# Another order of rows, and their sources loaded earlier, in a pairwise-interaction kernel

### Which function is being tuned?

```python
# emb_inputs (2048, 16, 256), weight (120, 256, 256), bias (120, 256), float32
row_idx, col_idx = np.triu_indices(16, k=1)
p = emb_inputs[:, row_idx]
q = emb_inputs[:, col_idx]
out = jnp.einsum('bpe,pef->bpf', p, weight) * q + bias     # (2048, 120, 256)
```

### Which lines change?

The order of the rows is changed. In the first pass the rows of 5, 6, 1 and 3 pairs become rows of 5, 1, 3 and 6 pairs; in the second the rows of 5, 6, 3 and 1 become 5, 3, 6 and 1. The field loads, the turns in which sources are rounded and the turns of the Strassen sums are set anew. The kernel before loads the source of its second row third at the start (after the first source and fields 3 and 8) and rounds it in turn 1; after the change the second source is field 3, rounded in turn 2. The source of the seventh row was loaded and rounded in turn 15; after the change the source of the sixth row, the same field, is loaded in turn 12 and rounded in turn 13, and that of the seventh is loaded in turn 13 and rounded in turn 16. In the last turn a Strassen pair is also finished, as the row before now ends with one.

```diff
--- before.py
+++ after.py
@@ -52,12 +52,12 @@
 PLAIN_TURN = (False, 2)
 ROW_PLANS = (
     (0, 1, (3, 8, 6, 4, 7), (PLAIN_TURN, PLAIN_TURN, (True, 1), (True, 1))),
-    (0, 0, (3, 8, 4, 6, 7, 5), ((True, 1), (True, 1), (True, 1), (True, 1))),
     (0, 3, (4,), (PLAIN_TURN,)),
     (0, 2, (3, 8, 4), (PLAIN_TURN, PLAIN_TURN, PLAIN_TURN)),
+    (0, 0, (3, 8, 4, 6, 7, 5), ((True, 1), (True, 1), (True, 1), (True, 1))),
     (1, 1, (3, 8, 4, 6, 7), ((True, 1), (True, 1), (True, 2))),
+    (1, 2, (3, 8, 4), (PLAIN_TURN, PLAIN_TURN, PLAIN_TURN)),
     (1, 0, (3, 8, 4, 6, 7, 5), ((True, 1), (True, 1), (True, 1), (True, 1))),
-    (1, 2, (3, 8, 4), (PLAIN_TURN, PLAIN_TURN, PLAIN_TURN)),
     (1, 3, (4,), (PLAIN_TURN,)),
 )
 ROWS = len(ROW_PLANS)
@@ -71,10 +71,10 @@
 
 
 FIELD_LOADS = (
-    (0, 3, 1, None), (0, 8, 2, None), (0, 0, 3, None), (0, 4, 4, None), (0, 6, 5, None),
-    (0, 7, 6, 1), (0, 5, 0, 4), (0, 2, 3, 5), (1, 1, 7, 6),
-    (1, 3, 6, 8), (1, 8, 5, 8), (1, 0, 3, 9), (1, 4, 0, 9), (1, 6, 1, 10), (1, 7, 2, 11),
-    (1, 5, 4, 13), (1, 2, 7, 15),
+    (0, 3, 1, None), (0, 8, 2, None), (0, 6, 3, None), (0, 4, 4, None), (0, 7, 5, None),
+    (0, 2, 6, 1), (0, 0, 0, 3), (1, 1, 6, 6), (0, 5, 7, 7), (1, 3, 0, 8),
+    (1, 8, 1, 10), (1, 4, 2, 10), (1, 6, 4, 11), (1, 2, 5, 12), (1, 7, 3, 12),
+    (1, 0, 6, 13), (1, 5, 7, 16),
 )
 PLACES = 8
 LEAD_WEIGHTS = 4
@@ -213,8 +213,8 @@
 
 
 
-ROUND_LEFT = {0: 2, 1: 3, 2: 0, 3: 1, 4: 2, 5: 3, 6: 1}
-SUM_LEFT = {0: (1, 0), 3: (1, 1), 4: (1, 0)}
+ROUND_LEFT = {0: 1, 1: 0, 2: 1, 3: 3, 4: 1, 5: 1, 6: 2}
+SUM_LEFT = {2: (1, 1), 3: (1, 1), 5: (1, 1)}
 
 
 def rounds_next(turn):
@@ -538,10 +538,15 @@
 
             def last_plain(turn):
 
-                pe.wait_ge(s_multiplied, 4 * len(STRASSEN))
-                if turn.k == 0:
-                    pe.wait_ge(x_lo_ready, TILES * (turn.row + 1))
+                b = turn.b
+                product_3(b)
+                pe.wait_ge(x_lo_ready, TILES * (turn.row + 1))
+                pe.wait_ge(s_multiplied, 4 * (len(STRASSEN) - 1))
                 for k, (half, piece) in enumerate(LAST_PIECES):
+                    if k == 1:
+                        product_4(b)
+                    if k == len(LAST_PIECES) - 1:
+                        pe.wait_ge(s_multiplied, 4 * len(STRASSEN))
                     pe.wait_ge(w_lo_ready, half.count + 1)
                     pe.wait_ge(multiplied, half.before.count + 1)
                     for c in range(CHUNKS):
@@ -852,8 +857,9 @@
                         round_row(turn.row + 1, 0)
                     if a is None and not splits_next(turn):
                         round_row(turn.row + 1, 1)
-                if not early and turn is not TURNS[-1]:
-                    add_plain_bias(turn.halves[0])
+                if not early:
+                    if turn is not TURNS[-1]:
+                        add_plain_bias(turn.halves[0])
                     if b:
                         add_c1_bias(b, turn.prior.h_c1)
                 if b:
```

### Where does the old version spend its time?

How to read it: one execution, slowest core, us unless ns; L and a number is a source line. 1 busy time by engine, 2 the same in 40 slices (tenths; PEclk the granted TensorE clock), 3 DMA queues, 4 the chain that set the end, 5 groups by cost and what they waited for, 6 DMA issues and landing times.

```text
span 192.7 us, 3252 instructions; the slowest of 8 cores (191.0 to 192.7 us)
## 1 busy us (share of the span) xinstructions
PE 168.8 (88%) x698; PEld 133.1 (69%) x698; DVE 135.1 (70%) x166; ACT 133.8 (69%) x224; POOL 97.0 (50%) x155
## 2 busy tenths in 40 slices
PE   6597837978979999999998998999719999998992
PEld 4375616766868888868865877887517888886882
DVE  1276706699997875685996899998724885859253
ACT  3435378259999786777767977399196687497463
POOL 0115617838668764213296998845618354224110
PEclk9999995899999999999999999999966999999999
DMA  4999999994999999999999999999964555556546
GB/s 68 270 265 321 333 360 321 374 339 173 209 267 316 316 290 418 234 293 338 322 334 325 327 337 374 386 327 286 378 278 165 218 218 218 219 214 244 202 175 260
DMA packets 14563, 54.49 MB, mean 283 GB/s; under 512 B 1744, under 2 KB 2000, under 8 KB 12496
## 3 DMA queue, kind: packets, MB, share of 16 engines
q1 hardware_dynamic: 11232, 38.82, 58.0%
q10 hardware_dynamic: 3312, 15.47, 26.2%
HBM read 22.82 MB, written 31.46 MB: 282 GB/s over the span
## 4 chain that ended last, share of the span: by engine, by line
PE 42%; DMA 20%; issue 11%; DVE 10%; ACT 8%; SPq 4%; POOL 2%; ACTq 1%; DVEq 0%; POOLq 0%
DMA fields<-xt 20%; PE parts L557 18%; PE sums L533 14%; PE parts L533 7%; DVE staged L1008 2%; ACT staged L750 2%; DVE t_raw L971 2%; DVE staged L1012 2%; DVE x_split L958 1%; PE parts L549 1%; ACT x_split L720 1%; SPq L430 1%; SPq L452 1%; DVE t_split L964 1%; SPq L434 1%
## 5 line engine op out<-in xcount | busy, mean ns | idle before, releaser
L533 PE MATMUL sums<-x_split,w_plain 128*128 128x512 f32 x264 | 67.4, 398 | 0.3 <-DVE staged L1008 0.3
L533 PEld LDWEIGHTS sums<-x_split,w_plain 128*128 128x128 f32 x264 | 50.9, 193 | 11.7 <-issue 0.7
L557 PE MATMUL parts<-t_split,w_strassen 128*128 128x512 f32 x156 | 45.0, 410 | 13.0 <-ACT parts L736 10.2
L873 POOL TENSOR_TENSOR w_plain<-raw,w_plain 128x256 fp32r<-128x256 f32 x34 | 28.9, 849 | 50.2 <-ACT w_plain L679 50.1
L750 ACT ACTIVATE staged<-staged,biases 128x1024 f32<-128x1024 f32 x32 | 36.7, 1151 | 19.4 <-DVE staged L1008 19.4
L557 PEld LDWEIGHTS parts<-t_split,w_strassen 128*128 128x128 f32 x156 | 29.5, 195 | 23.2 <-issue 17.7
L1012 DVE TENSOR_TENSOR staged<-parts,fields 128x512 f32<-128x512 f32 x52 | 34.6, 684 | 3.5 <-DMA fields<-xt 1.6
L1008 DVE TENSOR_TENSOR staged<-sums,fields 128x1024 f32<-128x1024 f32 x23 | 28.0, 1219 | 10.2 <-PE sums L533 10.0
L557 PE MATMUL parts<-x_split,w_strassen 128*128 128x512 f32 x117 | 31.8, 396 | 0.5 <-DVE staged L1008 0.5
L557 PEld LDWEIGHTS parts<-x_split,w_strassen 128*128 128x128 f32 x117 | 22.2, 191 | 5.8 <-issue 1.2
L533 PE MATMUL parts<-x_split,w_plain 128*128 128x512 f32 x96 | 23.4, 392 | 2.6 <-DVE staged L1008 1.2
(11 more groups left out here) (42 smaller groups left out, 170.6 us busy)
## 6 DMA issues: line engine op xcount, KB each, us to landing
out<-staged SPq DMA_DIRECT2D x58, 512.0 KB, 12.4
fields<-xt ACTq DMA_DIRECT2D x12, 1024.0 KB, 13.5
fields<-xt SPq DMA_DIRECT2D x4, 1024.0 KB, 20.5
raw<-wt ACTq DMA_DIRECT2D x11, 256.0 KB, 7.8
fields<-xt SPq DMA_DIRECT2D x4, 256.0 KB, 7.8
fields<-xt SPq DMA_DIRECT2D x2, 512.0 KB, 9.6
raw<-wt SPq DMA_DIRECT2D x4, 256.0 KB, 16.6
out<-staged SPq DMA_DIRECT2D x3, 256.0 KB, 2.7
```

The costliest lines, as they stand in the source:

```text
L533: mm = pe.matmul(bank, w_plain[:, w, m, PLAIN_BLOCK[m][c]], x_split[:, turn.row % 2, x, c, tile(t)], start=(c == 0 and w == HI and x == HI ...
L557: mm = pe.matmul(parts[:, bank], w_strassen[:, w, weights], samples(x), start=(opens and w == HI and x == HI), stop=(closes and w == LO), ...
L873: nc.gpsimd.tensor_tensor(w_plain[:, LO, half.m], raw_of(half.unit)[:, half.m::2], w_plain[:, HI, half.m].bitcast(F32), ALU.subtract).then ...
```

### How long did it take before?

| | |
|---|---|
| time, median of 3 | 194.17 us (194.03 to 201.99) |
| the profiled execution's own time | 194.22 us |
| its span | 192.7 us on the slowest core, 191.0 to 192.7 over the cores |
| PE, weight loads | 168.8 us (88%), 133.1 us (69%) |
| DVE, ACT, POOL | 135.1 us (70%), 133.8 us (69%), 97.0 us (50%) |
| HBM | 22.82 MB read, 31.46 MB written, 282 GB/s |
| 1 MB field loads issued by ACT | 12, median 13.5 us from issue to landing |
| 1 MB field loads issued by SyncE | 4, median 20.5 us |

### What did the forecast say?

TensorE was taken to bound the kernel, busy for 168.8 of 192.7 us. From 194.2 us, less 6.8 and 5 for the two gaps, plus 1 for new waits and 0.3 for stores, came 183.7 us, range 179.5 to 188.5 us.

### Did it help?

The edit saved 5.6% of the run time.

The new kernel takes 183.49 us (median of 4 runs, 182.91 to 183.85) against 194.35 us for the kernel before (median of its 4 runs beside it). The ratio is 0.9443, with a 95% interval of 0.9409 to 0.9478. The profiled execution took 183.85 us, and its cores span 178.8 to 182.3 us, where they spanned 191.0 to 192.7 us before. Some executions in the later sets of runs had a lowered TensorE clock on part or all of the cores, so there the spans of single cores are compared by the clock that each was granted.

What follows compares the result with a forecast made beforehand.

Steps and rivals of the forecast that it cites:

- the first hole: TensorE idle 4.20 us near 25 us, behind ACT's wait for the second row's source; 6.2 us with low clock, counted as 5.
- The second hole: TensorE idle 4.83 us at 138.84 us, behind ACT's wait for a late-loaded row source; closing it should give back 6.8 us.
- The low clock behind a hole: After each TensorE gap the granted clock stays lower for a few microseconds, costing about 2 us more per gap.
- 1 us of new waits at the changed rows: New row changes fall among full ACT and DVE turns, which was put at 1 us of added waits.
- The end: Last turn: the Strassen half moves 9 matmuls and adds none; two more stores near the end may cost 0.3 us.
- The way to the other side: DMA truly limits the first 140 us, TensorE's lead is lost, a new gap opens: 191 to 193 us; within 2% 0.05.

### Why was the prediction right in its time and wrong on the first hole?

The forecast was 183.7 us with a range of 179.5 to 188.5 us, faster by over 2%; 183.49 us was measured against 194.35 us. The main cause of the gain is that two holes of TensorE are closed. Each is a wait that an engine hands on because it works in program order: the second is made by one load that landed late, the first by late loads and by work of DVE that stood ahead of what TensorE needed. On cores at full clock, on one chip, the kernel before spans 192.1 us; with only the load of one row source moved from turn 15 to turn 13, in exchange with another load, it spans 186.6 us; and the whole change spans 180.8 us.

**The second hole, near 139 us: the mechanism was right, the size too large.** It was put at 6.8 us, 4.8 us of idle TensorE and 2.0 us of low clock behind it. Swapping two loads, and nothing else, gave 5.5 us. ACT's wait of 3.9 us for the field was gone and TensorE's wait for the copy behind it fell from 4.8 to 0.9 us. The 4.8 us were read from the slowest core; the eight cores of the kernel before have 3.0 to 4.9 us there, median 4.4 us. With that median, the 2.0 us of low clock and the 0.9 us that are left, an estimate is 4.4 + 2.0 - 0.9 = 5.5 us, as measured. The new row order of the second pass and the new last turn have no share in it: with the old ones kept and the new first pass, the cores at full clock span 179.9 us against 180.4 us.

**The low clock behind a hole: right.** Before, with TensorE idle from 138.7 to 143.5 us, the granted clock was 0.50, the lower of the two levels of 1.2 and 2.4 GHz, from 141 to 147 us, and six matmuls took 2.18 us, where they had taken 1.52 us. On the slowest core of the new kernel it is 1.00 in each stretch of 10 us from 30 to 180 us. The Trainium skill says the same ("TensorE: Matmul & The Clock Gate", "What's actually happening"): an idle TensorE is gated down to 1.2 GHz and a busy one goes back to 2.4 GHz. The trace agrees.

**The first hole, near 25 us: the failed step.** The prediction said that the 4.2 us of idle TensorE and 2.0 us of low clock came from ACT's wait for the source of the second row, with the landing of the last field as a brake of about 1 us on what would come back. The size, 5 us, was nearly right: the old first pass put back into the new kernel costs 5.8 us. The cause was not. The 4.2 us were those of the slowest core; on the other seven TensorE stood 0.6 to 3.2 us for that copy, and then 0.9 to 2.4 us near 34 us for a sum that DVE makes. With only ACT's wait taken away TensorE did 113 to 123 matmuls by 45 us, as before (117 to 122): DVE waited 3.7 us for field 6, which came last, and POOL 3.4 us for weights. With the new order of the field loads besides, it did 134 or 135 on cores at full clock, against 139 to 151 in the new kernel. So the early source and the load order are about half, and only together.

The other half comes with the row order and the rounding turns that go with it. In the traces it is mostly DVE: with the old rows DVE subtracts the source of the second row and forms its Strassen sums, 1.5 and 2.1 us, ahead of the sum that TensorE needs, and TensorE waits 2.4 us for it on six of eight cores even with early source and new load order. In the new kernel the second row is one plain pair, which has no Strassen sums and is subtracted later, and no core has that wait. The raw weights of the second Strassen pair come about 1 us sooner too (median 24.8 us in place of 25.8 us). How the half divides between these two is read from the traces and was not tried: no kernel ran with the old rows and this work of DVE put behind the sum.

**1 us of new waits at the changed rows: not found in the sum.** On two of the four full-clock cores of a further profile of the new kernel TensorE waits 1.35 and 1.75 us for DVE at 115 to 116 us. But all its waits behind 50 us add up to 2.6 to 4.4 us a core, where they are 4.0 to 4.1 us before with the second hole left out.

**The end: too small.** The last turn's two further stores were put at 0.3 us. From the end of ACT's last operation to the end of the span there are 3.0 to 4.7 us over the eight cores, median 3.7 us, where there were 2.2 to 3.4 us, median 2.5 us. The chain that ended last, new kernel:

```profile
177.10 0.51 ACT staged L872
```

and the page's row for the last stores:

```profile
out<-staged SPq DMA_DIRECT2D x3, 256.0 KB, 4.3
```

On the slowest core these are 182.3 - 177.6 = 4.7 us. Before they were 192.7 - 190.3 = 2.4 us, and such a store landed after 2.7 us. With the old last turn and the old rows of the second pass the median core is 0.5 us shorter, so not all of this is lost in the span.

**The way to the other side, a lead of TensorE lost again to a full DMA, did not come.** DMA is as full as before up to 140 us, and TensorE still kept its lead (498 matmuls by 130 us on core 0, against 471). It did show when the start was mended and the late load left: on one core at full clock the lead of 15 matmuls at 130 us was gone at 150 us, in a second hole of 6.3 us; on the other most of it was left.

**That the sum came so close is in part luck.** The second hole was put 1.3 us too high, the first 0.8 us too low, and the 1.3 us for new waits and the end came to 0.5 us or less.

### What carries over to other kernels?

An engine that works in program order turns a load that lands late into a wait for all behind it, so look at which engine stands in front of the idle one and how long ahead its load was issued; here one swapped line of the load table, which issued the load two turns sooner than its 10.6 us of notice, gave 5.5 us. At a start where several loads race, the wait that shows is only the first of a row of equal ones: ask, for each field and each weight, when it lands and when it is first needed, and what an engine does for the next row ahead of what is needed now, before one wait is priced at its full length. Read more cores than the slowest: it had the longest wait for ACT here and not the wait for DVE that seven others show. A lead gained early is kept only if no late load stands further on.

### What did the runs show of the hardware?

**A third level of the clock, held to the end, and in some executions on single pairs of cores.** In the first timing all eight cores ran at a mean granted clock of 0.97 to 1.00 with the new kernel, in all four executions. On another chip the same kernel was lowered to 0.81 on cores 0 to 3 in the profiled execution and not on cores 4 to 7. Its stretches of 42 to 86 and 86 to 130 us on cores 3 and 4 (length, busy us of PE, PEld, DVE, ACT, POOL with instructions, then granted clock, DMA share, GB/s):

```profile
42.00:86.00 44.00, 42.59 (x176) 33.82 (x177) 37.12 (x43) 34.45 (x57) 26.86 (x40) 0.96 1.01 324
86.00:130.00 44.00, 43.95 (x168) 36.22 (x167) 31.79 (x42) 31.54 (x54) 22.30 (x40) 0.81 0.99 341
...
42.00:86.00 44.00, 42.53 (x182) 33.41 (x182) 37.35 (x43) 34.50 (x58) 27.58 (x42) 1.00 1.02 320
86.00:130.00 44.00, 42.16 (x185) 34.10 (x184) 34.19 (x45) 35.08 (x60) 23.62 (x40) 1.00 1.02 342
```

The clock of core 3 is 0.81 from 130 to 180 us too. At 0.81 the start of six matmuls and the start of what follows them are 1.57 us apart (84.95 to 86.52 us on core 2), where it is 1.36 us at full clock, 15% more and not the 23% of the clock alone; and core 3 spans 192.7 us where core 4 spans 181.0 us. In other executions one pair, cores 0 and 1, was lowered while cores 2 and 3 kept 0.99 to 1.00. The Trainium skill ("TensorE: Matmul & The Clock Gate", "Seeing it yourself") tells of a peak-current limiter that takes a whole die to 13/16 of the clock, 0.8125, once three of its cores run dense matmuls, and holds it. The level and the holding agree with these rows. That the whole die falls, and with three busy cores, does not: in four executions one pair of a die fell and the other did not, and in the first timing none did with all eight busy.

**The same saving is worth less on a lowered chip.** The swapped loads gave 5.5 us in the median span of cores at full clock and 2.0 us (193.2 against 195.2 us, one chip) and 4.0 us (193.8 against 197.8 us, another) in that of cores at 0.89 to 0.925. On the chip where all cores stood at 0.81 to 0.88 they gave 2.0 us in the median span (197.4 against 199.4 us) and 1.0 us in the time (201.15 against 202.15 us). The whole change gave 11.3 us on cores at full clock and 6.3 us in the median time on the same chip (194.26 against 200.55 us), where the slowest, lowered cores set it.
